# Key stores of one batch element each, row stores on SyncE's queue, and an altered schedule of turns and weight splits in a fused two-layer attention kernel

### Which function is being tuned?

```
def proj(x, W, bias):                       # W is 1024 x 1024
    y = x @ W.T + bias
    y = y.reshape(b, s, H, dk, M)           # H=16 heads, dk=16, M=4
    return jnp.transpose(y, (0, 2, 1, 3, 4))
qh = proj(layernorm(x), Wq, bq); kh = proj(ctx, Wk, bk); vh = proj(ctx, Wv, bv)
qh, kh, vh = (y + 0.1 * amp[0] * jnp.einsum('bhsdi,hij->bhsdj', y, interference) for y in (qh, kh, vh))
scores = jnp.einsum('bhqdm,bhkdm->bhqkm', qh, kh) / math.sqrt(dk)
...
x = x + jnp.tanh(g_xattn[0]) * attention(...)
x = x + jnp.tanh(g_ffn[0]) * ffn0(layernorm(x))
x = x + jnp.tanh(g_xattn[1]) * attention1(layernorm(x), ctx)
x = x + jnp.tanh(g_ffn[1]) * ffn1(layernorm(x))
```

### What does the change do?

- The key buffer `k0` is laid out as [batch, 32, 4, 4096] instead of [batch, 4, 32, 4096]. A key quadrant is stored by one transfer for each batch element and part, ten instead of five. The two transfers of ones become one.
- The 16 stores of turned x rows are issued by SyncE, at tick + 1 ahead of that tick's loads, and no longer by ScalarE behind its own copy.
- Turns 10 and 11 come at ticks 34 and 35 instead of 35 and 36; the x loads 10 to 15 come one tick earlier.
- Both halves of the next weight's block 0 are split high at i = 4 and low at i = 5, instead of one half at a time at i = 3, 4 (high) and i = 3, 6 (low). The low parts of block 6 come at i = 4 of the next phase instead of i = 5.

```diff
--- before.py
+++ after.py
@@ -249,9 +249,9 @@
     for w in (1, 2):
         for tick, place, r in ((-3, 1, 4), (-2, 1, 5), (-1, 1, 6), (0, 1, 7), (1, 2, 0), (2, 1, 1), (3, 1, 2), (3, 2, 3)):
             fill_at(28 * w - 7 + tick, place, ("w", w, r))
-    TURNS = (5, 7, 8, 10, 11, 13, 14, 15, 32, 33, 35, 36, 37, 38, 39, 41)
-    X_LOADS = {2: (0, 1, 2, 3), 7: (4,), 9: (5,), 10: (6,), 12: (7,), 30: (8, 9), 34: (10, 11), 35: (12,), 36: (13,), 37: (14,),
-               38: (15,)}
+    TURNS = (5, 7, 8, 10, 11, 13, 14, 15, 32, 33, 34, 35, 37, 38, 39, 41)
+    X_LOADS = {2: (0, 1, 2, 3), 7: (4,), 9: (5,), 10: (6,), 12: (7,), 30: (8, 9), 33: (10, 11), 34: (12,), 35: (13,), 36: (14,),
+               37: (15,)}
     for t, tick in enumerate(TURNS):
         fill_at(tick, 2, ("x", t))
     fills = [("w", 0, r) for r in range(4)]
@@ -269,7 +269,7 @@
         return (BUFFER[n, quad, 0], BUFFER[n, quad, 1]) if keyed(n) else (VALUE_BUFFERS[quad],)
 
     def pieces(n, part):
-        return (2, 3)[part] if n < 4 else (2 if n < 8 else 1)
+        return (4, 6)[part] if n < 4 else (2 if n < 8 else 1)
 
     total, FREE, KEPT = dict.fromkeys(RESULTS, 0), {}, {}
     for n in range(PHASES):
@@ -396,7 +396,7 @@
             def load_x(t):
                 if t == 0:
                     sp.wait_ge(mm, product_done(1))
-                    sp.wait_ge(unit_out, 32)
+                    sp.wait_ge(unit_out, 16)
                     sp.wait_ge(folded, NC)
                     sp.wait_ge(bias_mm, 1)
                     sp.wait_ge(gated, 1)
@@ -407,6 +407,11 @@
                 if t >= 4:
                     sp.wait_ge(x_out[t % 4], 16 * (t // 4))
                 sp.dma_start(xin[t % 4][:], e.i["x"][t]).then_inc(x_in[t % 4], 16)
+
+            def store_x(t):
+                sp.wait_ge(emptied, FILL["x", t] + 1)
+                rows = e.xn0.rearrange("(c p) t -> p c t", p=P)[:, :, t * P:(t + 1) * P]
+                sp.dma_start(rows, xturned[t % 4][:]).then_inc(x_out[t % 4], 16)
 
             def load_row(w, nth):
                 r = (nth + 4) % 8
@@ -452,17 +457,15 @@
                                  vals[bufs[0]][:]).then_inc(stored[bufs[0]], 16)
                     return
                 for part, buf in enumerate(bufs):
-                    if n >= 4:
-                        for b in range(2):
-                            rows = keys[buf][:, b].rearrange("p o t -> p (o t)")
+                    for b in range(2):
+                        rows = keys[buf][:, b].rearrange("p o t -> p (o t)")
+                        if n >= 4:
                             sp.dma_start(e.q_half(first + b, 1 - part, oh), rows).then_inc(stored[buf], 16)
-                        continue
-                    rows = keys[buf][:].rearrange("p b o t -> p b (o t)")
-                    for j, r in K_ROWS:
-                        if j % 2 == 1 - part:
-                            r = slice(4 * r.start, 4 * r.stop)
-                            to = e.k0[first:first + 2, j].rearrange("b r (p h x) -> (r p) b h x", p=4, h=2)[r, :, oh, :]
-                            sp.dma_start(to, rows[r]).then_inc(stored[buf], 16)
+                            continue
+                        for j, r in K_ROWS:
+                            if j % 2 == 1 - part:
+                                sp.dma_start(e.k0[first + b][r, j, :].rearrange("r (p h x) -> r p h x", p=4, h=2)[:, :, oh, :],
+                                             rows[4 * r.start:4 * r.stop]).then_inc(stored[buf], 16)
 
             def unit_queries(slot):
                 part = slice(16 * P * slot, 16 * P * (slot + 1))
@@ -472,7 +475,7 @@
             def unit_keys(slot):
                 part = slice(16 * P * slot, 16 * P * (slot + 1))
                 sp.dma_start(e.k_first[slot][:].rearrange("p s t -> p (s t)").bitcast(F32),
-                             e.k0[0].rearrange("j r x -> r j x")[:, :, part]).then_inc(first_in[slot], 16)
+                             e.k0[0][:, :, part].rearrange("r j x -> (r j) x")).then_inc(first_in[slot], 16)
 
             def output_weights(s):
                 sp.wait_ge(mm, product_done(77 + s))
@@ -495,12 +498,13 @@
             early_row(6)
             early_row(7)
             sp.wait_ge(unit_set, 1)
-            for k in range(2):
-                rows = e.k0[:, 0, 16 * k, :].rearrange("b (p x) -> b p x", p=4)
-                sp.dma_start(rows, unit[64 * k:64 * k + 64]).then_inc(unit_out, 16)
+            sp.dma_start(e.k0[:, 0:32:16, 0, :], unit[:]).then_inc(unit_out, 16)
             for n in range(PHASES):
                 for i in range(7):
                     T = 7 * n + i
+                    for t, tick in enumerate(TURNS):
+                        if T == tick + 1:
+                            store_x(t)
                     if i in (0, 1, 2, 3) and n + 1 < PHASES:
                         load_block(n + 1, (0, 1, 3, 5)[i])
                     if i == 0 and n > 0:
@@ -781,19 +785,18 @@
                     if v == 3 and w < 2:
                         if i == 3:
                             third_weight(w + 1, 0)
-                            weight_lo(w + 1, 0, 0)
                         if i == 4:
                             third_weight(w + 1, 1)
                         if i == 5:
                             for h in range(2):
                                 second_weight(w + 1, h)
+                                weight_lo(w + 1, 0, h)
                         if i == 6:
-                            weight_lo(w + 1, 0, 1)
                             for h in range(2):
                                 weight_lo(w + 1, 4, h)
-                    if v == 0 and w and i in (0, 1, 2, 3, 5):
+                    if v == 0 and w and i < 5:
                         for h in range(2):
-                            weight_lo(w, {0: 1, 1: 2, 2: 3, 3: 5, 5: 6}[i], h)
+                            weight_lo(w, (1, 2, 3, 5, 6)[i], h)
                     for t, tick in enumerate(TURNS):
                         if T == tick:
                             normalise(t)
@@ -845,10 +848,6 @@
                 else:
                     a = act.activation(xturned[f[1] % 4][:].rearrange("p (a c) t -> p a (c t)", a=2), both, ACT.Copy)
                 a.then_inc(emptied, 1)
-                if f[0] == "x":
-                    act.wait_ge(emptied, k + 1)
-                    rows = e.xn0.rearrange("(c p) t -> p c t", p=P)[:, :, f[1] * P:(f[1] + 1) * P]
-                    act.dma_start(rows, xturned[f[1] % 4][:]).then_inc(x_out[f[1] % 4], 16)
 
             def operand_hi(m):
                 n, i = divmod(m, 7)
@@ -963,13 +962,9 @@
                         result_hi(n, "C22")
                     if keyed(n) and i == 6:
                         result_hi(n, "C12")
-                    if v == 3 and w < 2 and i == 3:
-                        weight_hi(w + 1, 0, 0)
-                    if v == 3 and w < 2 and i == 4:
-                        weight_hi(w + 1, 0, 1)
-                    if v == 3 and w < 2 and i >= 5:
+                    if v == 3 and w < 2 and i >= 4:
                         for h in range(2):
-                            weight_hi(w + 1, (4, 1)[i - 5], h)
+                            weight_hi(w + 1, (0, 4, 1)[i - 4], h)
                     if v == 0 and w and i < 4:
                         for h in range(2):
                             weight_hi(w, (2, 3, 5, 6)[i], h)
@@ -1522,7 +1517,7 @@
                 sp.dma_start(qs[slot][:].rearrange("p s t -> p (s t)").bitcast(F32),
                              rows_twice(e.q0[b][:, :, part])).then_inc(qk_in[slot], 16)
                 sp.dma_start(ks[slot][:].rearrange("p s t -> p (s t)").bitcast(F32),
-                             e.k0[b].rearrange("j r x -> r j x")[:, :, part]).then_inc(qk_in[slot], 16)
+                             e.k0[b][:, :, part].rearrange("r j x -> (r j) x")).then_inc(qk_in[slot], 16)
 
             def load_values(u, s, i):
                 if s % NU == 0:
@@ -2445,7 +2440,7 @@
     e.xn0 = dram("xn0", [D, TOK])
     e.q0 = dram("q0", [B, 32, 2, 32 * P])
     e.q_half = lambda b, part, h: e.q0[b][:, part, :].rearrange("r (p h x) -> r p h x", p=4, h=2)[:, :, h, :]
-    e.k0 = dram("k0", [B, 4, 32, 32 * P])
+    e.k0 = dram("k0", [B, 32, 4, 32 * P])
     e.v0 = dram("v0", [B, P, D])
     e.x1 = dram("x1", [B, P, D]); e.x2 = dram("x2", [B, P, D]); e.x3 = dram("x3", [B, P, D])
     e.q1 = dram("q1", [B, P, D]); e.k1 = dram("k1", [B, P, D])
```

### Where does the old version spend its time?

How to read it: one execution, slowest core, us unless ns; L and a number is a source line. 1 busy time by engine, 2 the same in 40 slices (tenths; PEclk the granted TensorE clock), 3 DMA queues, 4 the chain that set the end, 5 groups by cost and what they waited for, 6 DMA issues and landing times. The chain is left out here.

```text
span 2009.0 us, 49337 instructions
## 1 busy us (share of the span) xinstructions
PE 1879.9 (94%) x19714; PEld 1536.2 (76%) x19714; DVE 1236.8 (62%) x1941; ACT 850.8 (42%) x1327; POOL 472.0 (23%) x382
## 2 busy tenths in 40 slices
PE   7969788999998999999999899999799999999998
PEld 7969788997886777777777578888567777767787
DVE  6745386548555555555555466655578888874546
ACT  5424444444223344444444223333366666764211
POOL 2000010001001201101101233333465666651000
PEclk9989899999997999999999999999899999999999
DMA  5567668453444644644543425554664444433444
GB/s 208 164 239 259 228 208 273 158 179 131 150 156 179 253 171 182 231 169 178 231 182 114 174 105 188 196 193 176 212 199 132 145 145 151 144 108 114 147 138 145
DMA packets 197850, 354.06 MB, mean 176 GB/s; under 512 B 57856, under 2 KB 116864, under 8 KB 189504
## 3 DMA queue, kind: packets, MB, share of 16 engines
q1 hardware_dynamic: 178960, 342.83, 48.8%
q10 hardware_dynamic: 18736, 9.00, 1.6%
HBM read 217.03 MB, written 134.22 MB: 175 GB/s over the span
## 5 line engine op out<-in xcount | busy, mean ns | idle before, releaser
L1053 PE MATMUL pj_banks<-pj_chi,pj_whi 128*128 128x256 f32 x896 | 261.6, 292 | 4.1 <-issue 3.8
L1053 PE MATMUL pj_banks<-pj_chi,pj_wlo 128*128 128x256 f32 x896 | 257.6, 288 | 0.0
L1053 PE MATMUL pj_banks<-pj_clo,pj_whi 128*128 128x256 f32 x880 | 253.3, 288 | 0.0
L1676 ACT ACTIVATE a_pt<-a_st_bank 128x1024 f32<-128x1024 f32 x128 | 131.1, 1024 | 269.7 <-PE a_st_bank L1725 269.7
L1053 PEld LDWEIGHTS pj_banks<-pj_chi,pj_whi 128*128 128x128 f32 x896 | 177.2, 198 | 4.7 <-issue 4.0
L2021 POOL TENSOR_TENSOR a_sm<-a_sm,a_nmax 113x1024 f32<-113x1024 f32 x84 | 159.5, 1906 | 80.7 <-DVE a_nmax L2072 78.0
L626 DVE TENSOR_TENSOR pj_clo<-pj_src,pj_chi 128x1024 fp32r<-128x1024 f32 x83 | 103.4, 1246 | 118.9 <-ACT pj_chi L861 118.8
L1053 PEld LDWEIGHTS pj_banks<-pj_chi,pj_wlo 128*128 128x128 f32 x896 | 176.4, 197 | 0.0
L1053 PEld LDWEIGHTS pj_banks<-pj_clo,pj_whi 128*128 128x128 f32 x880 | 173.8, 198 | 0.2
L1618 DVE TENSOR_REDUCE a_nmax<-a_s_bank 128x8 f32<-128x1024 f32 x122 | 149.3, 1223 | 22.6 <-PE a_s_bank L1713 16.2
L861 ACT ACTIVATE pj_chi<-pj_src 128x1024 fp32r<-128x1024 f32 x84 | 88.7, 1058 | 109.4 <-PE pj_banks L1059 76.9
(11 more groups left out here) (309 smaller groups left out, 4491.2 us busy)
## 6 DMA issues: line engine op xcount, KB each, us to landing
pj_src<-in_ctxT SPq DMA_DIRECT2D x32, 512.0 KB, 5.6
a_qs<-q SPq DMA_DIRECT2D x16, 1024.0 KB, 5.4
a_ks<-k SPq DMA_DIRECT2D x16, 1024.0 KB, 7.3
k<-pj_out_X SPq DMA_DIRECT2D x25, 512.0 KB, 6.3
a_vraw<-v SPq DMA_DIRECT2D x32, 304.0 KB
pj_xin<-in_x SPq DMA_DIRECT2D x16, 512.0 KB, 6.4
xn<-pj_xturned ACTq DMA_DIRECT2D x16, 512.0 KB, 7.5
pj_src<-xn SPq DMA_DIRECT2D x16, 512.0 KB, 6.1
```

Of the source, the lines that this page charges most:

```text
L1053: a = pe.matmul(to, (whi, wlo)[x][i][:, c, q * P:(q + 1) * P], (chi[m % HI_RING], low(m))[y][:, c, :], start=opens and q % 2 == c == x == ...
L1676: act.activation(pt[:, s % 2], st_bank[:].rearrange("p b (h x) -> p (b h) x", h=4), ACT.Exp).then_inc(expd, 1)
```

### How fast was the old version?

| what | value |
|---|---|
| time, median of 3 runs | 2010.97 us (2010.74 to 2012.06) |
| the profiled execution's own time | 2010.74 us |
| its span in the trace | 2009.0 us |
| TensorE matmul busy | 1879.9 us (94%) |
| TensorE weight load busy | 1536.2 us (76%) |
| VectorE busy | 1236.8 us (62%) |
| ScalarE busy | 850.8 us (42%) |
| GpSimd busy | 472.0 us (23%) |
| mean granted TensorE clock | 0.972 |
| transfers | 354.06 MB, mean 176 GB/s |

### What was predicted before the run?

TensorE was taken to bound the first stage, the only one affected, with stalls behind byte-limited transfers. Terms +3 + 2 + 2 - 4 gave +3 us, +4 with the lower clock: 2015 us, range 2002 to 2030.

### Did it help?

The kernel now needs 1.1% more time.

The changed kernel takes 2030.22 us (median of 4, 2026.55 to 2034.09) against 2010.86 us before; the ratio is 1.0109, 95% interval 1.0089 to 1.013. The profiled execution took 2026.97 us with a span of 2025.2 us, before 2010.74 and 2009.0.

What follows compares the result with a forecast made beforehand.

Steps and rivals of the forecast that it cites:

- The queue is limited by bytes there and the bytes stay the same, so splitting the stores costs little: First stage, 30 us before the largest stall: transfer engines busy throughout at 332 GB/s; the change moves the same bytes.
- 80 more issues of about 0.4 us, 32 us, mostly in slack: SyncE's queue, first stage: 80 added key stores take 80 x 0.4 = 32 us over 250 us, mostly in its slack.
- The key layout alters only later reads: nothing: Later reads of the keys: the layout alters them, but they are prefetched behind a busy TensorE, so no cost.
- 2 to 4 us on the early 16 us stall: First stage, TensorE's largest stall, 16.03 us, behind a late context block: charged 2 to 4 us more.
- 1 to 3 us on the wait for the weight rows: First stage, the 10.3 us wait for weight rows, behind ten key stores, then twenty: charged 1 to 3 us more.
- Row stores on SyncE's queue add waits that cost time: Sixteen row stores join SyncE's queue ahead of block loads; their cost lies within the charges to the two early waits.
- Weight splits crowd VectorE, 1 to 3 us: Ticks 26 and 32: weight splits of 2 x 1.2 us crowd VectorE, costing 1 to 3 us.
- earlier x loads win 3 to 5: Between 330 and 400 us: last x rows loaded a tick earlier may win back 3 to 5 of 7.6 us of waits.
- A stall also lowers the clock, 1 us: Whole sum: since a stall also lowers the clock, the total rises from +3 to +4 us.

### Why was the prediction wrong?

The kernel became 1.09% slower (interval 0.89 to 1.30%), 2030.22 us against 2010.86, because every key store in the new layout takes SyncE longer to issue than one of its size does in the old, and there are twice as many; the loads behind them on its queue come late. Nearly all of the loss arises between the turns (TensorE's transposes of normalised x rows) at ticks 15 and 32, 135.6 us apart before and 156.7 after. SyncE's time in key-store issues rose from 89.0 to 127.8 us. With the key layout and its stores put back in the changed kernel the time was 2009.44 us, ratio 0.9986 (0.9966 to 1.0005); with the key layout and its stores as the only change it was 2026.64 us, ratio 1.0063 (1.0039 to 1.0086).

Point by point:

- *The queue is limited by bytes there and the bytes stay the same, so splitting the stores costs little.* This is the step that failed. It was read from a stretch before, 30 us with the transfer engines at 332 GB/s, and held for the kernel before. The change moved the limit: in the burst at the end of the third key phase, before the weight rows' load, 30 key stores took the place of 15, the share of the transfer engines fell from 0.95 to 0.73, and the burst took 24.95 us instead of 17.97; the time to landing of a key store fell from 6.0 to 2.6 us (medians of all). A store that lands sooner while everything behind it comes later points to a queue limited by its issuer. SyncE's issues stood back to back in both bursts, so that alone doesn't tell the two limits apart. The Trainium skill names this case, in "Perfetto Trace Analysis", "What 'DMA-bound' means": a kernel can be bound on the issuing engine's sequencer, whose window in the trace is descriptor generation and not data movement. The trace agrees, with those numbers.
- *80 more issues of about 0.4 us, 32 us, mostly in slack.* The total came near, +38.8 us, but by luck: the sum took a fixed part of 0.377 us for each added issue, and each issue in the changed kernel takes 0.571 us at least. Nor was it mostly in slack. With the stores split in the old layout the issues start near 0.34 us and sum to 109.6 us, and the kernel took 2015.21 us, ratio 1.0015 (0.9997 to 1.0032): that is the cost of the number. The remaining 18 us come from the length of each. Part of them falls where ten or twenty stores stand before a load that TensorE is about to need.
- *The key layout alters only later reads: nothing.* For the reads this held: at the start of the next stage TensorE waited 2.3 us for the keys before and 2.8 after. But the layout alters the stores too, and the sum has no term for that. In [batch, 32, 4, 4096] the rows of one key axis are 16384 floats apart and the four parts of a row 1024, so rows and parts no longer form one even series of 128. Keeping the old order of axes and only padding each row by 64 floats, which breaks the same evenness, gave issues as long (132.0 us in all) and a loss as large, 2029.75 us against 2008.52, ratio 1.0087 (1.006 to 1.0114). With even pitches and the three levels merely written out the issues again started near 0.34 us and the time was 2016.69 us, ratio 1.0029 (1.0017 to 1.0042). The layout's price lay in the stores, not in the reads.
- *2 to 4 us on the early 16 us stall.* It grew from 16.03 to 16.69 us; it was 13.8 us in the trace with only the schedule changed, where the program is the same up to there, so a difference of 2 us in it is not to be read from one trace. The larger losses from the same kind of chain lay later, and the sum had no term for them. At 195 us a late context block kept VectorE waiting 17.88 us and TensorE 4.49. At 319 us the loads of x rows behind the last burst of key stores, issued 19.66 us later than before, kept VectorE waiting 6.81 us instead of 0.60, and TensorE's wait before its turn grew from 4.07 to 12.70 us. With the key layout and its stores as the only change that wait was 9.4 us, with only the schedule changed 6.6.
- *1 to 3 us on the wait for the weight rows.* 3.4 us, from 10.3 to 13.7.
- *Row stores on SyncE's queue add waits that cost time.* With only these moved the kernel took 2009.11 us, ratio 0.9966 (0.9944 to 0.9989), although SyncE then waits 71.9 us for ScalarE's copies and VectorE 32.7 us for context blocks instead of 15.9. TensorE's waits did not grow, 54.4 us against 55.8. In the changed kernel, putting the row stores back on ScalarE's queue gave 2032.54 us, ratio 1.0117 (1.0089 to 1.0144), no gain.
- *Weight splits crowd VectorE, 1 to 3 us; earlier x loads win 3 to 5.* The first was somewhat small. With the schedule alone TensorE's idle times at the moved splits, 5.5 and 7.4 us, are each about 1.7 us longer than the idle time there before, and its wait before the turn at tick 32 is 2.5 us longer. The second held: the waits of the later turns fell from 7.6 to 2.4 us with the schedule alone and to 4.2 in the changed kernel. With only the schedule changed the kernel took 2011.84 us, ratio 1.0009 (0.9989 to 1.0029).
- *A stall also lowers the clock, 1 us.* The granted clock over the first 600 us fell from 0.95 to 0.93. The three largest groups of matmuls in the stage took 775.6 us instead of 772.5; no run separates that from the spread between traces.

The direction forecast was right, the size of +4 us was not: the main term, the longer issues and the waits behind them, was missing from the sum, and the range ended 0.22 us below the result.

Left open: why the parts alone (+0.63, -0.34 and +0.09%) sum to 0.38% and together cost 1.09%. Key stores and schedule together, without the row stores, cost 1.17%. The traces, one of each kernel, don't explain it in full. Between the turns at ticks 15 and 32 the parts nearly add up: 13.7 us for the key layout and stores, 4.4 for the schedule and 0.0 for the row stores, against 21.1 for the whole. At the start of the next stage they are 16.2, 0.9 and -5.1 us, against 20.4. What follows that start took between 1372 and 1383 us in the ten traces, a spread of 11 us beside a gap of some 14, and the intervals of the ratios are each some 0.2 to 0.3% wide on either side.

### What carries over to other kernels?

Before a transfer is split or its tensor laid out anew, sum what its issues take on their queue in the stretch where a load stands behind them, and ask what one issue costs when nothing is backed up: the shortest issue of a group shows that, the median under backlog does not. Keep the DRAM side of a store in a pitch that continues over all of the partitions it is written from; an axis put in between, or padding, can lengthen every issue. A long wait on a transfer queue means nothing by itself: 72 us of them here made TensorE wait no longer.

### What did the runs show of the hardware?

- The issue of a store of 256 KB from 128 partitions took about 0.64 us (2.54 us for four) where the rows and parts of its destination don't form one even series and about 0.45 us (1.81 us for four, see below) where they do, on SyncE's queue. With the axes in the old order and padded rows the four took 2.54 us, with the new order 2.56.
- Stores of 60 partitions take longer to issue than stores of 128, though they move less: a group of six holds two of 128 and four of 60, so (4.85 - 2 x 0.64) / 4 = 0.89 us each with the uneven pattern and (3.19 - 2 x 0.45) / 4 = 0.57 us with the even one. The Trainium skill has, in "DMA: Bandwidth & Descriptors", "Why a DMA increments its semaphore by 16 and not by 1", that a transfer runs on the largest number of engines up to 16 that divides both outer dimensions, and that the issuing sequencer writes the rest of the increment itself. With outer dimensions of 60, or of 60 and 15 in the uneven pattern, that would be 15 engines; no run here separates that write from the rest of an issue.
- Rows of SyncE's queue in the run with split stores in the old layout, from which the figures of the even pattern come:

```profile
196.90 1.81 SPq L466 DMA_DIRECT2D k<-pj_out_B  x4
198.75 3.19 SPq L466 DMA_DIRECT2D k<-pj_out_A  x6
```
